# 44 turns of normalised tiles, whose results nobody reads, ahead of each expert loop

### What is the reference?

```python
x = x + 0.5 * ffn(layernorm(x), ...)     # 8 experts, top 2, inner width 512
x = x + attn(layernorm(x), ...)          # Mamba: projections, convolution, selective scan
x = x + 0.5 * ffn(layernorm(x), ...)

def ffn(x, ...):
    h = x + layer_norm(x, ln1) @ attn_w.T
    t = layer_norm(h, ln2)
    logits = t @ gate_w.T                # router
    top_vals, top_idx = top_k(logits, 2)
    rw = softmax(top_vals)               # weights of the two experts of each token
    for e in range(8):
        oe = (silu(t @ gate_proj[e].T) * (t @ up_proj[e].T)) @ down_proj[e].T
        out = out + comb[:, e] * oe      # comb: rw where the token chose e, else 0
    return h + out
```

### Which lines change?

A loop of 44 turns (matrix transposes of one 128 x 128 tile on TensorE) stands ahead of the two waits in front of the first gathered tile's turn. They read the normalised tiles and the identity, and write into two banks of PSUM that the down products write later; no semaphore is waited for or raised, and nothing reads the results. The function runs twice, so 88 turns are added.

```diff
+SPARE_TURNS = 44
...
+                for i in range(SPARE_TURNS):
+                    t.transpose(bank[:, 4 + i % 2, 0:P], normed[:, i % NT, :], ident[:])
+
                 pe.wait_ge(plan_ready, r + 1)
                 pe.wait_ge(big_in, 16 * 3 * (r + 1))
                 turn_in(0)
```

### What did one profiled run look like?

How to read it: one execution, slowest core, us unless ns; L and a number is a source line. 1 busy time by engine, 2 the same in 40 slices (tenths; PEclk the granted TensorE clock), 3 DMA queues, 4 the chain that set the end, 5 groups by cost and what they waited for, 6 DMA issues and landing times.

```text
span 609.3 us, 11014 instructions
## 1 busy us (share of the span) xinstructions
PE 469.8 (77%) x3478; PEld 423.0 (69%) x3478; DVE 419.6 (69%) x917; ACT 368.7 (61%) x660; POOL 326.3 (54%) x242
## 2 busy tenths in 40 slices
PE   3634999999906956898889879896561799999960
PEld 2523999999903525787778767785461699999960
DVE  7995444444449979999899898894989344444425
ACT  4513666666504899989889888861730566666610
POOL 1014777777320004999997887881002677677630
PEclk9855999999967996889798797798755699999995
DMA  8610111112050021344333422310920111111206
GB/s 302 254 40 22 44 46 48 42 50 47 21 138 1 9 80 42 95 106 102 105 86 94 107 77 88 102 37 17 396 70 1 40 44 50 40 47 51 40 21 193
DMA packets 34153, 48.69 MB, mean 80 GB/s; under 512 B 5870, under 2 KB 22579, under 8 KB 33330
## 3 DMA queue, kind: packets, MB, share of 16 engines
q1 hardware_dynamic: 29106, 38.66, 20.9%
q0 software_dynamic: 4992, 9.32, 5.9%
HBM read 40.36 MB, written 8.52 MB: 80 GB/s over the span
## 4 chain that ended last, share of the span: by engine, by line
PE 50%; DVE 31%; issue 6%; ACT 6%; DMA 4%; POOL 1%; SPq 0%; DVEq 0%; POOLq 0%; ACTq 0%
PE bank L794 24%; PE bank L805 11%; DVE hid L1283 4%; PE bank L924 3%; DVE stats L1033 3%; DVE x L1208 3%; PE bank L956 2%; PE bank L931 2%; DVE actT L1283 2%; DVE aT L1283 2%; DVE down_w L1283 2%; DVE normed L1044 2%; PE bank L784 2%; DVE dtu L1142 1%; PE bank L975 1%
## 5 line engine op out<-in xcount | busy, mean ns | idle before, releaser
L1167 DVE TENSOR_TENSOR actT<-bank,sg 128x512 f32<-128x512 f32 x78 | 53.9, 691 | 118.3 <-PE bank L794 115.4
L421 POOL DMA_INDIRECT rows<-t_rows,source x78 | 82.2, 1054 | 52.8 <-issue 26.1
L794 PE MATMUL bank<-tT,x 128*128 128x128 f32 x832 | 106.2, 283 | 1.7 <-DVE tT L1174 1.7
L794 PEld LDWEIGHTS bank<-tT,x 128*128 128x128 f32 x832 | 101.2, 199 | 3.1 <-DVE tT L1174 3.1
L429 POOL DMA_INDIRECT y_rows<-y_row,dest x78 | 79.1, 1015 | 41.0 <-DVE y_row L1182 21.2
L676 ACT ACTIVATE up_w<-gate_w,y_row 128x256 f32<-128x256 f32 x192 | 81.3, 495 | 6.9 <-PE bank L924 6.8
L556 ACT ACTIVATE sg<-bank 128x512 f32<-128x512 f32 x78 | 46.6, 597 | 61.9 <-PE bank L794 61.9
L805 PE MATMUL bank<-down_w,actT 128*128 x624 | 82.6, 275 | 0.1
L924 PE MATMUL bank<-ident,up_w 128*128 128x128 f32 x384 | 59.1, 306 | 23.4 <-DVE hid L1283 7.2
L805 PEld LDWEIGHTS bank<-down_w,actT 128*128 128x128 f32 x624 | 75.8, 192 | 0.4 <-issue 0.4
L924 PEld LDWEIGHTS bank<-ident,up_w 128*128 128x128 f32 x384 | 50.8, 160 | 27.9 <-issue 27.9
(11 more groups left out here) (183 smaller groups left out, 1006.6 us busy)
## 6 DMA issues: line engine op xcount, KB each, us to landing
c_row<-bc_rows SPq DMA_DIRECT2D x48, 256.0 KB, 3.3
gate_w<-in_gate_w SPq DMA_DIRECT2D x2, 2048.0 KB, 8.7
up_w<-in_up_w SPq DMA_DIRECT2D x2, 2048.0 KB, 13.1
down_w<-in_down_w SPq DMA_DIRECT2D x2, 2048.0 KB, 17.8
normed<-bc_rows SPq DMA_DIRECT2D x16, 256.0 KB, 4.3
t_rows<-normed SPq DMA_DIRECT2D x2, 1024.0 KB, 5.3
normed<-y_rows SPq DMA_DIRECT2D x8, 256.0 KB, 4.5
x<-y_rows SPq DMA_DIRECT2D x8, 256.0 KB, 5.4
```

Source lines behind the costliest of these rows:

```text
L421: g.indirect_dma_start(out=rows[:, b, :], out_offset=None, in_=t_rows, in_offset=bass.IndirectOffsetOnAxis(ap=source[:, n:n + 1], axis=0), ...
L794: ins = t.matmul(bank[:, 2 * k + m % 2, bass.ts(i, P)], w_now[n % W_RING][:, k, bass.ts(i, P)], tile[:, n % TILES, :], start=True, stop=True)
L1167: v.tensor_tensor(actT[:, m % 2, :], bank[:, 2 + m % 2, :], sg[:, m % 2, :], ALU.mult).then_inc(mul_done, 1)
```

### What were the times without the change?

| | |
|---|---|
| median of three runs | 607.74 us (606.31 to 608.8) |
| the profiled execution's own time | 611.07 us |
| span of the profiled execution | 609.3 us |
| mean granted TensorE clock | 0.853 |
| TensorE matmul busy | 469.8 us (77%) |
| VectorE busy | 419.6 us (69%) |
| ScalarE busy | 368.7 us (61%) |
| GpSimd busy | 326.3 us (54%) |

### Did it help?

Change in run time: -0.55%.

The changed kernel takes 604.34 us (median of 12 runs, 602.58 to 606.21) against 607.41 us before (12 runs, 605.96 to 610.1). The ratio is 0.9945 with a 95% interval of 0.9928 to 0.9962, so the change saves 3.1 us, between 2.3 and 4.4.

What follows compares the result with a forecast made beforehand. TensorE's half-clock first products were taken to lie on the chain ending each loop. About 3.0 us given back, less turns ending 0.4 to 1.4 us late, left about 4.2 us over two loops: 603.5 us, range 601.5 to 606.3.

Steps and rivals of the forecast that it cites:

- the half clock at the loop's start lies on the path that sets the end: First expert tiles' gate and up products: said to run at half clock on the chain that ends the loop.
- the clock owes 3.0 us in each loop: Each expert loop's start: about 2.0 us in the first 16 products, 0.7 in the second, 0.3 in turns between.
- The 0.3 us for the turns of the gathered tiles between: Turns between the first products of each loop: 0.3 us more owed to the half clock.
- the turns end 0.4 to 1.4 us after the row: Before the first gathered row's turn: 44 added turns end 1.4 us late, or 0.4 if the products just before count.
- the rise at 5.8 us after steady work began: Second loop: clock rises some 5.8 us after steady work began, making about 24 slow added turns and 20 fast.
- The sum: Both expert loops: each gains 1.6 to 2.6 us, about 4.2 us for two.
- The other side: Before the first row: clock stays half, turns end 3.8 us late, kernel about 609.5 us; chance of slower 0.05.

### Why was the prediction right?

The time fell because TensorE's granted clock was already at its upper level (1.00, 2.4 GHz) when the first gathered row arrived. This is shown, not only argued. With the turns the granted clock at the first gate and up products is 1.00 instead of 0.50, and 16 of them take 2.05 us instead of 3.78 us. Where the turns left the clock at half by then, nothing was gained: 32 turns placed ahead of the routing plan's products changed the time by a ratio of 1.0003 (0.998 to 1.0025), 44 narrow products in place of the turns by 1.0003 (0.9983 to 1.0023), and in both the first 16 products took 3.8 us. With 24 turns the clock rose, but it had fallen again for most or all of the first products, which took 3.68 and 3.78 us, and the ratio was 0.9992 (0.9972 to 1.0012).

The prediction was 603.5 us, from a gain of 1.6 to 2.6 us in each of two loops; 604.34 us were measured. The mechanism was the one forecast. That the sum came so near is partly luck: two of its terms were too large and worked against each other. Point by point:

- That the half clock at the loop's start lies on the path that sets the end: right. The kernel takes 3.1 us less with both starts faster, and with the turns in the first block alone it gained 1.3 us (0.1 to 2.6), which fits half of that.
- That the clock owes 3.0 us in each loop: too much. It set 3.78 us, from the first product's start to the last one's end, against 1.79 us, which is the time up to the next instruction's start in the running loop. Counted alike, up to the start of the turn that follows, the first 16 products took 3.58 us before and take 1.88 us with the turns: 1.7 us less, not 2.0. For the second 16 the difference is 0.4 to 0.5 us, not 0.7. The 0.3 us for the turns of the gathered tiles between was right. That makes 2.4 us in the two starts of the kernel before. Other starts owe less: in the second loop of the run with turns in the first block alone, with the narrow products and with the turns ahead of the plan's products, the second 16 products took 2.05 us, as fast as with the turns. From the start of the plan's last products to that of the first down products, seven traced starts at half clock (nothing behind the plan's products, or narrow products there) took 14.72 to 15.22 us, 14.88 on average. The four starts in which full turns had raised the clock and did not hold up the row took 12.66 to 12.79 us, 12.74 on average. So on average the clock owes some 2.1 us a loop.
- That the turns end 0.4 to 1.4 us after the row: also too much, and this made up for the first. It took the rise at 5.8 us after steady work began in the second loop of the kernel before; the granted clock of 0.76 between 480 and 484 us puts it at 481.9 us, which is 5.4 us after. Worked out from the mean clock of 2 us stretches, the rise came 1.7 to 5.0 us after the turns' start in the seven loops with 36, 44 or 56 turns that were traced, and the 44 turns took 6.0, 6.4 and 7.2 us. They were through 0.7 and 0.2 us before the row in two loops and some 0.4 us too late in the third (the row's turn began 7.56 us after the plan's last products, 7.19 us with 36 turns).
- The sum: 2.1 us a loop were forecast, and the timed 3.1 us are about 1.5 us a loop, just under the forecast 1.6 to 2.6 us. The three traced starts with 44 turns average 12.84 us, 2.04 us less than the 14.88 us. That makes 4.1 us for two loops, inside the timed interval of 2.3 to 4.4 us. Whether the 1.0 us between 4.1 and the timed 3.1 is chance or something in the untraced runs stays open. The row held up by 44 turns is an unlikely cause, since 36 turns, which end sooner, gained 3.2 us (1.9 to 4.4) and not more.
- The other side (the clock does not rise before the turns are done, and turns that end too late cost more than they give): the clock rose during the turns in every traced loop that had full turns behind the plan, so this did not come. That late turns eat the gain is right as a mechanism. With 56 turns the products were as fast, but in one of two traced loops the first row was turned 1.8 us later than with 36, and only 1.0 us of gain (-0.3 to 2.4) was left.

The Trainium skill, "TensorE: Matmul & The Clock Gate", section "What's actually happening", says that the clock has two states, 1.2 and 2.4 GHz, that activity releases the upper one, and that where the change falls differs from run to run. The traces agree: the rise in the loops with 36, 44 or 56 turns came 1.7 to 5.0 us after the turns began. The same page of the Trainium skill, section "HAM oscillation — how this bites in real kernels", says that a wait for a DMA between groups of products can put the clock back, and that the slow start is then paid each time. The traces with 24 turns agree: the pauses ahead of the row were 1.81 and 2.54 us, the clock fell in or shortly after them, and the first 16 products took 3.68 and 3.78 us in the two loops. The loops whose pause was left empty, some 6.5 us, show nothing of this, since their clock was at 0.50 before the pause began.

### What carries over to other kernels?

Where TensorE idles ahead of a stage that it bounds, and the stage's first products run at half the granted clock, work whose result nobody needs can raise the clock in the idle time; the most that it can bring is the difference of those first products at the two levels, here some 2.1 us a loop. The filling must end close to the awaited transfer: 36 and 44 turns gained 3.2 and 3.1 us, 24 lost the clock in the pause behind them, 56 held up the row. Check in the trace that the clock is up at the first real product, since filling that kept TensorE busy did not always raise it.

### What did the runs show of the hardware?

- During the 44 narrow products (8 columns each) the granted clock stayed at 0.50, also in a stretch of 2 us in which the profile shows TensorE busy for 2.00 us; in the stretch of the same place with full turns it was 0.75, then 1.00.
- With 24 turns the granted clock of the first loop was 1.00 in the stretch of 2 us behind them and 0.58 in the next, in which the first products had already begun; a fall can come after the work has started again. With 32 turns ahead of the plan's products it fell from 1.00 to 0.50 in the midst of these products, which kept TensorE busy for 1.54 of 4.00 us.
- Executions differ elsewhere by as much as the change is worth. From the first down products of the first loop to the plan's last products of the second, the eight traces took either 401.5 to 401.9 us (five of them) or 403.5 to 404.7 us (the kernel before, the changed one and 24 turns), and the spans of the kernels with narrow or early turns were 604.7 us although their timed medians equal those of before. A single span of this kernel can't judge a change of 3 us; the length of the stage that was changed can.
